# Loading a token tile of the transposed adjacency in one transfer of 16 KB rows instead of two halves

**Profile.** How to read it: one execution, slowest core, us unless ns; L and a number is a source line. 1 busy time by engine, 2 the same in 40 slices (tenths; PEclk the granted TensorE clock), 3 DMA queues, 4 the chain that set the end, 5 groups by cost and what they waited for, 6 DMA issues and landing times. The chain is left out here.

```text
span 1253.2 us, 13125 instructions
## 1 busy us (share of the span) xinstructions
PE 1048.0 (84%) x4197; PEld 523.2 (42%) x4197; DVE 778.4 (62%) x1196; ACT 587.7 (47%) x1031; POOL 25.3 (2%) x38
## 2 busy tenths in 40 slices
PE   2877889995896538769999999981999999949997
PEld 1333334443555338643444344440333333325664
DVE  3533444445895532269888789967788888862332
ACT  3444332214883112255555455533677777625664
POOL 0000000000000001100000000000000020000000
PEclk9999999998998658978999899995999999979999
DMA  8999999972523008300000000001030369017885
GB/s 300 419 420 419 419 418 419 400 276 63 188 106 112 1 25 269 109 1 1 1 0 1 1 1 1 1 1 58 25 124 30 142 124 190 7 68 273 301 314 188
DMA packets 64356, 194.58 MB, mean 155 GB/s; under 512 B 6217, under 2 KB 20203, under 8 KB 55853
## 3 DMA queue, kind: packets, MB, share of 16 engines
q1 hardware_dynamic: 58268, 179.20, 37.3%
q0 software_dynamic: 6032, 14.69, 5.6%
HBM read 137.24 MB, written 14.68 MB: 121 GB/s over the span
## 5 line engine op out<-in xcount | busy, mean ns | idle before, releaser
L441 PE MATMUL gcn_acc<-gcnp_cols,gcnp_y 128*128 128x512 f32 x512 | 228.2, 603 | 45.2 <-DMA gcnp_cols<-in_adjT 25.8
L1418 PE MATMUL att_psum<-att1p_z,keep_x 128*128 128x512 f32 x512 | 234.4, 611 | 15.8 <-DVE att1p_z L1383 15.8
L1623 PE MATMUL att_acc<-att2p_z,keep_x 128*128 128x512 f32 x512 | 223.5, 599 | 27.7 <-DVE att2p_z L1601 27.7
L1372 ACT ACTIVATE att1p_z<-attn_r_rows,attn_token 128x2048 f32<-128x2048 f32 x64 | 133.9, 2095 | 125.1 <-PE att_psum L1418 124.7
L1583 ACT ACTIVATE att2p_above<-attn_r_rows,attn_token 128x1024 f32<-128x1024 f32 x128 | 158.6, 1240 | 69.3 <-DVE att2p_z L1601 64.3
L1601 DVE SCALAR_TENSOR_TENSOR att2p_z<-att2p_above,attn_token,masked_mask 128x1024 f32<-128x1024 f32 x128 | 164.6, 1287 | 37.6 <-PE att_acc L1623 37.5
L441 PEld LDWEIGHTS gcn_acc<-gcnp_cols,gcnp_y 128*128 128x128 f32 x512 | 96.7, 192 | 176.2 <-issue 172.1
L1383 DVE SCALAR_TENSOR_TENSOR att1p_z<-att1p_z,attn_token,masked_mask 128x2048 f32<-128x2048 f32 x64 | 150.3, 2349 | 21.3 <-ACT att1p_z L1372 21.1
L1623 PEld LDWEIGHTS att_acc<-att2p_z,keep_x 128*128 128x128 f32 x512 | 88.4, 191 | 162.5 <-DVE att2p_z L1601 98.9
L1418 PEld LDWEIGHTS att_psum<-att1p_z,keep_x 128*128 128x128 f32 x512 | 96.7, 194 | 139.6 <-issue 121.9
L357 ACT ACTIVATE gcnp_rows<-gcnp_rows 128x1344 f32<-128x1344 f32 (+7 forms) x56 | 75.8, 1353 | 149.2 <-DMA gcnp_rows<-in_adj 148.6
(11 more groups left out here) (324 smaller groups left out, 969.2 us busy)
## 6 DMA issues: line engine op xcount, KB each, us to landing
gcnp_cols<-in_adjT SPq DMA_DIRECT2D x64, 1024.0 KB, 10.5
mlp_picked<-masked_mask SPq DMA_DIRECT2D x64, 512.0 KB, 3.4
sw_scratch<-slig_sw SPq DMA_DIRECT2D x16, 512.0 KB, 2.7
slis_sw<-sw_scratch SPq DMA_DIRECT2D x16, 512.0 KB, 5.1
masked_mask<-in_L_ffn_WrT SPq DMA_DIRECT2D x2, 4096.0 KB, 12.1
masked_mask<-masked_mask POOLq DMA_DIRECT2D x2, 4096.0 KB, 38.3
gcnp_rows<-in_adj SPq DMA_DIRECT2D x12, 672.0 KB, 8.6
gcnp_rows<-in_adj SPq DMA_DIRECT2D x8, 928.0 KB, 9.9
```

Source lines behind the costliest of these rows:

```text
L441: last = nc.tensor.matmul(acc[:, c, :], y[:, t % 2, :], cols[:, 2 * (t % 2) + k // 4, (c % 4) * BANK:(c % 4 + 1) * BANK], start=t == 0, st ...
L1372: nc.scalar.activation(z[:, n % RING, :], core.r_rows[:, half * HALF:(half + 1) * HALF], ACT.Relu, scale=core.token[:, j, LOW:LOW + 1], bi ...
L1418: last = nc.tensor.matmul(core.psum[:, ACC_BANKS[half][k], :], core.x[:, j, :], z[:, n % RING, k * BANK:(k + 1) * BANK], start=j == 0, sto ...
L1623: last = nc.tensor.matmul(acc[:, 2 * c + k, :], core.x[:, j, :], z[:, c % 2, k * BANK:(k + 1) * BANK], start=j == 0, stop=j == NT - 1)
```

**Old kernel.**

| what | value |
|---|---|
| median of 3 runs | 1255.12 us (1252.33 to 1255.56) |
| profiled execution | 1255.13 us, span 1253.2 us |
| PE busy over the span | 1048.0 us (84%) |
| DVE busy over the span | 778.4 us (62%) |
| matmuls of this stage (L441) | 512, 228.2 us busy, idle before them 45.2 us, most by the columns' transfers (25.8) |
| masks (L401) | 64, 77.1 us busy, mean 1222 ns |
| column transfers (L341) | 64 of 1024 KB, 10.5 us from issue to landing (median) |

**Reference program.**

```python
def _L0_gnn_ref(H, A_tilde, W):
    d_inv_sqrt = jnp.sum(A_tilde, axis=1) ** (-0.5)
    A_norm = d_inv_sqrt[:, None] * A_tilde * d_inv_sqrt[None, :]
    H_next = A_norm @ H @ W
    return jax.nn.relu(H_next)

# in reference(): layer norm of x, graph layer, residual; later stages follow
# the second graph layer masks its attention by the same matrix:
att = jnp.where(adj > 0, e, NEG_INF)
```

**Change tried.** The columns of a tile come by one transfer into one buffer of 128 rows of 16 KB. There are still two such buffers, the same memory as before. Each has one arrival semaphore; it is loaded again when the whole tile's mask has been made and all its matmuls are done. The mask of a tile is one operation on 4096 elements a partition, and TensorE waits for the whole tile ahead of its first matmul. The order of the banks stays.

```diff
-    adj_cols = core.args["adjT"].rearrange("(t p) (h c) -> t h p c", p=P, h=2)
+    adj_cols = core.args["adjT"].rearrange("(t p) c -> t p c", p=P)
...
-    cols = st.sb("cols", [P, 4, HALF])
+    cols = st.sb("cols", [P, 2, N])
...
             def load_cols(t):
-                for k in range(2):
-                    if t >= 2:
-                        sp.wait_ge(cols_masked, 2 * (t - 2) + k + 1)
-                        sp.wait_ge(cols_used, 2 * (t - 2) + k + 1)
-                    sp.dma_start(cols[:, 2 * (t % 2) + k, :], adj_cols[t, bank_order(t)[4 * k] // 4]).then_inc(cols_in[2 * (t % 2) + k], 16)
+                if t >= 2:
+                    sp.wait_ge(cols_masked, t - 1)
+                    sp.wait_ge(cols_used, t - 1)
+                sp.dma_start(cols[:, t % 2, :], adj_cols[t]).then_inc(cols_in[t % 2], 16)
...
             def keep_mask(t):
-                for k in range(2):
-                    h = bank_order(t)[4 * k] // 4
-                    dve.wait_ge(cols_in[2 * (t % 2) + k], 16 * (t // 2 + 1))
-                    nc.vector.tensor_scalar(core.mask[:, t, h * HALF:(h + 1) * HALF], cols[:, 2 * (t % 2) + k, :],
-                                            0.0, MARK, ALU.is_gt, ALU.mult).then_inc(cols_masked, 1)
+                dve.wait_ge(cols_in[t % 2], 16 * (t // 2 + 1))
+                nc.vector.tensor_scalar(core.mask[:, t, :], cols[:, t % 2, :],
+                                        0.0, MARK, ALU.is_gt, ALU.mult).then_inc(cols_masked, 1)
...
-                    if k % 4 == 0:
-                        pe.wait_ge(cols_in[2 * (t % 2) + k // 4], 16 * (t // 2 + 1))
+                    if k == 0:
+                        pe.wait_ge(cols_in[t % 2], 16 * (t // 2 + 1))
...
-                    if k % 4 == 3:
+                    if k == NB - 1:
                         last.then_inc(cols_used, 1)
```

More of the change, by code:

```diff
@@ L302, in gcn_propagate @@
     rows_in = [st.sem(f"rows_in{k}") for k in range(SLOTS)]
-    cols_in = [st.sem(f"cols_in{k}") for k in range(4)]
+    cols_in = [st.sem(f"cols_in{k}") for k in range(2)]
     rows_summed = st.sem("rows_summed")
@@ L392, in scaled_tokens @@
                 if t >= 2:
-                    dve.wait_ge(cols_used, 2 * (t - 2) + 2)
+                    dve.wait_ge(cols_used, t - 1)
                 nc.vector.tensor_scalar(y[:, t % 2, 1:F], core.x[:, t, 1:F], mean[:, t:t + 1], scale[:, t:t + 1],
@@ L440, in _ @@
                         pe.wait_ge(strip_read, s)
-                    last = nc.tensor.matmul(acc[:, c, :], y[:, t % 2, :], cols[:, 2 * (t % 2) + k // 4, (c % 4) * BANK:(c % 4 + 1) * BANK],
+                    last = nc.tensor.matmul(acc[:, c, :], y[:, t % 2, :], cols[:, t % 2, c * BANK:(c + 1) * BANK],
                                             start=t == 0, stop=t == NT - 1 or (t % GROUP == GROUP - 2 and c == s),
@@ L445, in _ @@
                         last.then_inc(strip_done, 1)
-                    if k % 4 == 3:
+                    if k == NB - 1:
                         last.then_inc(cols_used, 1)
-            pe.wait_ge(cols_used, 2 * NT)
+            pe.wait_ge(cols_used, NT)
 def gcn_finish(core, st):
```

**Predicted.** Full DMA queues bound the propagation to about 180 us, then PE from 188.09; there whole-tile reloads make six pairs of 15.57 us, ending 13.9 us later, taken as 12.4. It predicted 1267.5 us, between 1259 and 1272.

**Outcome.** The kernel now needs 1.5% more time.

The changed kernel takes 1272.59 us as a median of 4 runs (1270.03 to 1275.69), the kernel before 1254.8 (1252.33 to 1255.56): a ratio of 1.0154, with a 95% interval of 1.0132 to 1.0176, and the medians are 17.8 us apart. The ratio and its interval are worked out over the single runs, so they aren't quite the quotient of the medians. The forecast was 1267.5 in a range of 1259 to 1272. The profiled execution took 1272.57 us with a span of 1270.9.

The account below looks back on a forecast made before the run.

Parts of the forecast that it names:

- The first part hides the change: Propagation up to about 180 us: full DMA queues, 420 GB/s at a share of 1.02, hide the two moved waits.
- The removed mask operations are off the path: Propagation: the 32 mask operations removed, a few tenths of a us each at most, are not on the path.
- A shift of about 2.5 us at the start of the late tiles: Late tiles' start: waiting for a further MB at 419 GB/s adds 2.5 us; tile 19's columns land at 198.6.
- Six pairs of late tiles at 15.57 us each: Twelve tiles after tile 19: two buffers turn in 6.87 + 8.7 = 15.57 us for two tiles, against 13.74.
- one landing time for all late tiles, 8.7 us for 2 MB: Late tiles: a half's median 6.2 us near the stage's end plus 2.5 for a further MB gives 8.7 us.
- 1.5 us taken off the sum: Propagation: 12.4 us later instead of 13.9, as overlapping halves lengthen each other's landing; with the fastest landing, 5.8 us, 11.
- The sum: Late tiles: tile 31 starts at 292.0 and ends at 298.9 us, 13.9 us later than before.
- The stages behind it only move: Stages after the propagation: they only move, with no time of their own added.

**Why the prediction was wrong in size and right in mechanism.**

**The main cause.** In the last 14 of the 32 tiles (18 to 31, the late tiles) TensorE sets the pace: the kernel before ran their products without a gap. There the changed kernel puts the reload of a buffer in series with TensorE: release at the end of a tile, issue, all 2 MB landed, start. That is 7.84 us from issue to start (278.78 to 286.62 us in the trace); with the 7.18 us for which TensorE holds the buffer (271.60 to 278.78), two tiles take 15.02 us where they took 13.84. From the start of tile 18 to the end of tile 31 the changed kernel took 110.3 us and the kernel before 96.9. With the change in tiles 16 to 31 alone it was 110.6, and the kernel took 1273.2 us against 1251.99. With the change in tiles 0 to 15 alone it took 1258.97 against 1253.82, and its trace has the stage 0.85 us longer. It takes both waits: with the release by whole tiles alone the kernel took 3.4 us more, with TensorE's wait for whole tiles alone 5.9, and with both, and still two transfers a tile, 19.2. The two alone add up to 9.3 us. So the single transfer of 16 KB rows did no harm that the times show.

**The first part hides the change: held for the most part.** It was said that up to about 180 us the full DMA queue covers the later start. The changed kernel moved 419 GB/s from 100 to 140 us, where it was 420, and began tile 18 at 190.28 instead of 188.09 us. The timed 5.1 us of the change in tiles 0 to 15 alone is more than that kernel's trace explains.

**The removed mask operations are off the path: held.** They fell from 77.1 to 73.3 us busy; the time went up all the same.

**A shift of about 2.5 us at the start of the late tiles: held,** with 2.2 us. Tile 19 was to start at 198.6 us and started at 198.18.

**Six pairs of late tiles at 15.57 us each: the step that failed.** The forecast took one landing time for all late tiles, 8.7 us for 2 MB, and full clock throughout, so that every pair would be alike. A tile's columns are issued when the tile two before it is done, so the issues at 205.36, 225.30, 240.17, 255.51, 270.62 and 285.66 us and the end at 300.59 bound the pairs. They took 19.94, 14.87, 15.34, 15.11, 15.04 and 14.93 us. Two things were wrong, to opposite sides:

- Five pairs were shorter than forecast, 2.6 us in sum. The landing was put together from the 6.2 us of a half at the end of the stage and 2.5 for another MB; from 240 us on, 2 MB landed in 7.7 to 7.8. Part of the 6.2 us was waiting behind the half before it, as the forecast itself had held possible: where TensorE alone waited for whole tiles, halves issued from 271 us on landed in 5.0 to 5.4. On the other side a tile after a gap holds its buffer for 7.18 us, not 6.87.
- The first pair was 4.4 us longer. Tile 21's columns, issued at 205.36 us, landed after 11.0 us; TensorE stood still for 3.29 us. Behind that gap its clock was granted at half. The windows of the changed kernel (busy time of PE, PEld, DVE, ACT and POOL, then clock, DMA share and GB/s):

```profile
215.00:217.00 2.00, 0.52 (x1) 0.50 (x2) 0.63 (x1) 0.00 (x0) 0.00 (x0) 0.84 0.81 252
217.00:219.00 2.00, 2.00 (x3) 0.67 (x2) 1.66 (x1) 0.52 (x1) 0.00 (x0) 0.50 0.95 395
219.00:221.00 2.00, 2.00 (x5) 0.90 (x4) 0.32 (x2) 1.45 (x3) 0.00 (x0) 0.80 0.94 399
```

A share of 0.50 is 1.2 of 2.4 GHz. The two tiles from 216.48 us took 15.61 us where two at full clock took 13.97: 1.6 us that the forecast had no term for.

That landings aren't even over the late tiles stood in the trace of the kernel before. The forecast took the DMA queue as below full from 188 us on, from windows that begin at 240 us, and read the landings from 255 us on. But from 180 to 220 us the queue was as full as earlier, with 421 GB/s, and a half issued between 204 and 212 us took 9.7 us. The rows below are that window and these landings in the kernel before, and then the landings of the changed kernel from 205 to 217 us (11.0 and 10.3 us for its two tiles):

```profile
180.00:220.00 40.00, 39.02 (x89) 16.61 (x90) 19.29 (x33) 10.71 (x18) 0.00 (x0) 1.00 1.02 421
gcnp_cols<-in_adjT SPq DMA_DIRECT2D x2, 1024.0 KB, 9.7
gcnp_cols<-in_adjT SPq DMA_DIRECT2D x2, 2048.0 KB, 10.6
```

The adjacency's rows issued behind the columns there are pieces of 832 and 576 KB, near the end 320 KB. Why that transfer took 11.0 us and its neighbours 8.5 and 10.3 isn't shown.

**1.5 us taken off the sum: the other miss.** The sum said 13.9 us for the stage, and the forecast went down to 12.4, as overlapping halves might lengthen each other's landing. The stage came to 15.6: 2.2 at its start, 10.4 of waits for columns in the late tiles, 1.6 of clock, and the rest, 1.4, from the tiles after a gap, which take 7.1 us instead of 6.92. The discount was right for the landings near the end, and the late landing outweighed it.

**"The stages behind it only move": neither held nor refuted.** They took 2.1 us more in the changed kernel's trace (968.9 against 966.8). But the five experiments' kernels, with the same code there, took from 962.6 to 967.0 in their traces. So this much lies near what one execution differs from another, and whether the change has a part in it is open.

By the traces the miss is then 1.7 us of the sum, 1.5 taken off it, and 2.1 behind the stage. Together they put the measured 1272.59 us 5.1 us above the forecast of 1267.5 and 0.6 above the range's upper end of 1272. The mechanism, the reload in series with TensorE, was right. That the sum missed by 1.7 us only is in part luck, as 2.6 us too much in five pairs made up for most of the 4.4 us too little in one. The range should have allowed for uneven landings and for the clock behind a long wait.

The Trainium skill, in SBUF — State Buffer, "The DMA setup-cost knee", fits a transfer's time as about 2 us plus its bytes at 436 GB/s; an estimate from it for 2 MB is 6.8 us. The trace had 7.7, even for the tile issued at 278.78 us with no other issued behind it before 285.66: from 279.3 to 286.4 us the queues moved 2.11 MB, which is that tile. Here the measurement decides. By 6.8 us the two buffers would nearly have kept up, an estimate of 14.1 us for two tiles against 13.84. The same section advises the largest single transfer for work that transfers bound. The first part's trace doesn't speak against that, as the rate there was 419 against 420 GB/s, but it shows no gain either; in the late part the transfer's own duration is in the loop.

**What to carry to other kernels.**

With two buffers a coarser transfer cost little while the transfers bound the loop: 0.85 us in a trace, though 5.1 in the times. Where the engine bounds it, compare the full round (release, issue, landing of the whole buffer, start) with the time the engine spends on the other buffer; here 7.84 us against about 6.9. If it is longer, keep either the release or the arrival in halves: each alone left 3.4 or 5.9 us, where both together cost 17.8. When a loop goes over from transfers that bind to an engine that binds, sum the two parts apart, and read the landing times in each stretch: here a half took 9.7 us near 205 us and 6.2 near the end. Give the upper end of a range room for one late landing and a stretch at half clock.

**What the runs showed of the hardware that was not expected.**

A wait of about 2 to 3.5 us in TensorE's work can be followed by half clock, in tiles that had been at full clock, and need not be. It happened after 3.29 us at 216.48 in the changed kernel, and after 2.98 us at 175.30 with the change in tiles 16 to 31 alone (the pair took 15.66 us), where the windows show:

```profile
175.00:177.00 2.00, 1.70 (x2) 0.84 (x3) 1.73 (x1) 0.48 (x1) 0.00 (x0) 0.57 1.04 428
177.00:179.00 2.00, 2.00 (x4) 0.86 (x3) 0.56 (x1) 1.88 (x4) 0.00 (x0) 0.57 1.03 439
179.00:181.00 2.00, 2.00 (x6) 0.83 (x5) 0.39 (x2) 0.34 (x2) 0.00 (x0) 1.00 0.94 382
```

Other waits of the same length had no such effect. These rows are from the kernel before, from the one with the release alone by whole tiles, and, the last two, from the changed one with two transfers a tile:

```profile
49.73 8.80 PE L441 MATMUL gcn_acc<-gcnp_cols,gcnp_y 128*128 128x512 f32 x16 [2.98 <-DMA gcnp_cols<-in_adjT]
49.92 7.11 PE L441 MATMUL gcn_acc<-gcnp_cols,gcnp_y 128*128 128x512 f32 x16 [2.98 <-DMA gcnp_cols<-in_adjT]
92.10 7.10 PE L439 MATMUL gcn_acc<-gcnp_cols,gcnp_y 128*128 128x512 f32 x16 [3.34 <-DMA gcnp_cols<-in_adjT]
178.39 15.67 PE L439 MATMUL gcn_acc<-gcnp_cols,gcnp_y 128*128 128x512 f32 x32 [2.57 <-DMA gcnp_cols<-in_adjT]
```

A tile of 8.80 us was partly at half clock (0.50 from 51 to 53 us), one of 7.10 or 7.11 at full clock. So 2.98 us of waiting went both ways, 3.34 us left the clock at 1.00, and 2.57 did not: the length of the wait alone doesn't decide it, and no run shows what does. From 220 us on, waits of 0.9 to 1.4 us in the changed kernel left the clock at 1.00. The Trainium skill, in TensorE: Matmul & The Clock Gate, "HAM oscillation — how this bites in real kernels", says that waits for transfers between batches of matmuls can throw the clock back so that the next batch begins slow; the traces show this in some cases and not in others, at 1.6 to 1.7 us a time (15.61 and 15.66 against 13.97).

A single execution's trace can also miss what the timed runs show: with the change in tiles 0 to 15 alone the profiled span was 1253.0 us while the median of the runs was 1258.97.
